# The output chunk of TensorE's step, placed between the scores and the next step's queries

**Profiler page.** The page is one execution under the profiler, slowest core; times in us unless marked ns, Lnnn a source line. Parts: engine busy times, 40 slices in busy tenths (PEclk is TensorE's granted clock), DMA queues, the critical chain, the costliest instruction groups (busy, mean ns, idle before and its releaser), DMA issues.

```text
span 298.3 us, 7467 instructions
## 1 busy us (share of the span) xinstructions
PE 276.0 (93%) x2830; PEld 232.4 (78%) x2830; DVE 225.5 (76%) x573; ACT 228.6 (77%) x430; POOL 106.9 (36%) x141
## 2 busy tenths in 40 slices
PE   7989999999999999999999999998897779999960
PEld 7668778878878787888778878886686679999960
DVE  1889977766778997877899786788877706988970
ACT  4598888888798788879878888986866608888860
POOL 7025211323232422454342145434116410555552
PEclk9999999999999999999999999999999999999995
DMA  6859999990000000000000000000001056566500
GB/s 199 228 156 339 323 273 273 273 240 2 2 3 0 2 0 3 11 10 11 11 0 2 2 10 11 11 9 2 1 2 38 19 170 220 174 220 207 176 32 1
DMA packets 31719, 27.37 MB, mean 92 GB/s; under 512 B 1771, under 2 KB 25270, under 8 KB 31684
## 3 DMA queue, kind: packets, MB, share of 16 engines
q1 hardware_dynamic: 29828, 24.48, 29.7%
q0 software_dynamic: 1248, 2.14, 2.2%
q10 hardware_dynamic: 608, 0.28, 0.4%
HBM read 9.46 MB, written 11.78 MB: 71 GB/s over the span
## 4 chain that ended last, share of the span: by engine, by line
PE 80%; DVE 9%; ACT 4%; issue 3%; DMA 1%; POOL 1%; POOLq 0%; DVEq 0%; SPq 0%; ACTq 0%
PE ps_work L1010 9%; PE ps_scores L1064 8%; PE ps_work L1012 7%; PE ps_work L1011 7%; PE ps_scores L1267 6%; PE ps_scores L1058 6%; PE ps_work L1005 5%; PE ps_ctx L1093 4%; PE ps_ctx L1095 4%; PE ps_ctx L1094 4%; PE ps_scores L1278 3%; PE ps_proj L1278 3%; PE ps_work L1046 3%; PE ps_proj L1010 2%; PE ps_proj L1012 2%
## 5 line engine op out<-in xcount | busy, mean ns | idle before, releaser
L419 POOL TENSOR_SCALAR_AFFINE_SELECT probs<-probs 128x512 f32<-128x512 f32 x64 | 47.3, 762 | 128.0 <-ACT probs L498 127.9
L498 ACT ACTIVATE probs<-ps_scores,log_factor 128x1024 f32<-128x1024 f32 x64 | 54.3, 902 | 15.2 <-PE ps_scores L1058 15.0
L680 DVE TENSOR_TENSOR p_lo<-probs,p_hi 128x1024 f16<-128x1024 f32 x64 | 58.3, 951 | 3.7 <-ACT p_hi L505 3.6
L505 ACT CAST p_hi<-probs 128x1024 f16<-128x1024 f32 x64 | 50.3, 836 | 0.2 <-POOL probs L419 0.2
L1064 PE MATMUL ps_scores<-w2T 64*128 64x256 f32 x256 | 50.2, 389 | 0.0
L1058 PEld LDWEIGHTS ps_scores<-w2T 64*128 64x128 f32 x256 | 35.5, 186 | 13.1 <-issue 11.2
L1093 PEld LDWEIGHTS ps_ctx<-v_hi,p_hi 128*128 128x128 f16 x384 | 34.7, 98 | 11.6 <-issue 8.5
L483 ACT ACTIVATE w2T<-ps_work,small 128x512 f32<-128x512 f32 x64 | 40.7, 696 | 2.4 <-PE ps_work L1012 2.4
L1058 PE MATMUL ps_scores<-w2T 64*128 64x128 f32 x256 | 42.0, 284 | 0.0
L1093 PE MATMUL ps_ctx<-v_hi,p_hi 128*128 128x65 f16 x384 | 38.4, 195 | 2.7 <-DVE p_lo L680 1.3
L1094 PE MATMUL ps_ctx<-v_lo,p_hi 128*128 128x64 f16 x384 | 38.2, 193 | 0.0
(11 more groups left out here) (194 smaller groups left out, 643.7 us busy)
## 6 DMA issues: line engine op xcount, KB each, us to landing
slots<-fill SPq DMA_DIRECT2D x4, 2244.0 KB, 21.3
w1n<-wb SPq DMA_DIRECT2D x23, 259.0 KB
w2n<-in_L_ffn_w_dram SPq DMA_DIRECT2D x1, 2048.0 KB, 15.1
w2n<-slots SPq DMA_DIRECT2D x19, 66.0 KB, 2.2
x_all<-in_L_attn_states_dram SPq DMA_DIRECT2D x1, 768.0 KB, 9.1
wb<-in_L_attn_Wq_dram SPq DMA_DIRECT2D x2, 256.0 KB, 3.7
wb<-in_L_attn_Wk_dram SPq DMA_DIRECT2D x2, 256.0 KB, 4.1
wb<-in_L_attn_Wv_dram SPq DMA_DIRECT2D x2, 256.0 KB, 4.9
```

What stands on the lines that cost most here:

```text
L419: pool.affine_select(out=v, in_=v, compare_op=ALU.is_ge, fill=0.0, base=0, pattern=[[0, 4], [1, P]], channel_multiplier=-1).then_inc(probs ...
L498: act.activation(probs[:, g % 2, cols], ps[:, cols], ACT.Exp, scale=DH ** -0.5, bias=log_factor[:]).then_inc(exp_done, 1)
L505: act.copy(p_hi[:, g % 2, cols], probs[:, g % 2, cols]).then_inc(p_hi_ready, 1)
L680: dve.tensor_tensor(p_lo[:, g % 2, cols], probs[:, g % 2, cols], p_hi[:, g % 2, cols], ALU.subtract).then_inc(probs_ready, 1)
```

**Timings so far.**

- time, median of 3 runs: 299.96 us (299.96 to 300.19)
- the profiled execution's own time: 300.31 us
- its span in the trace: 298.3 us
- TensorE matmul busy: 276.0 us (93%)
- ScalarE busy: 228.6 us (77%)
- VectorE busy: 225.5 us (76%)
- GpSimd busy: 106.9 us (36%)
- TensorE's share of the chain that ended last: 80%
- mean granted TensorE clock: 0.987

**Task.**

```python
# states: 8 x 256 x 128, 16 heads of 64
q, k, v = (proj(Wq, bq), proj(Wk, bk), proj(Wv, bv))   # tanh(states @ W + bias), by heads
alpha = jnp.einsum('bhqd,bhkd->bhqk', q, k) / jnp.sqrt(jnp.float32(d))
alpha = jnp.where(causal, alpha, jnp.finfo(jnp.float32).min)
alpha = jax.nn.softmax(alpha, axis=-1)
ctx = jnp.einsum('bhqk,bhkd->bhqd', alpha, v)
ctx = ctx.transpose(0, 2, 1, 3).reshape(b, s, h * d)
return jnp.tanh(ctx @ Wo + bo)
...
x = _layernorm(x + _L0_attn_ref(x, ...), axis=-1)
x = _layernorm(x + _L0_ffn_ref(x, ...), axis=-1)
```

**Modification.**

`project_out(k - 3)`, the output chunk, is issued directly after `scores(k)` and ahead of `project_qk(k + 1)`; before, it stood after `turn_ctx(k - 2)` and ahead of the values. Nothing else changes: the same matmuls, the same waits inside `project_out`, the same order on the other engines.

```diff
             for k in range(GROUPS):
                 i, s = k % 8, k // 8
                 scores(k)
+                if k >= 3:
+                    project_out(k - 3)
                 if k + 1 < GROUPS:
                     project_qk(k + 1)
                 if k >= 1:
@@ -1201,8 +1203,6 @@
                     contexts(k - 1)
                 if k >= 2:
                     turn_ctx(k - 2)
-                if k >= 3:
-                    project_out(k - 3)
                 for m in value_units(k):
                     if m < GROUPS:
                         project_v(m)
```

**Outcome.** New time over old: 1.0148, so slower.

The changed kernel takes 304.54 us (median of 4 runs, 304.0 to 304.66) against 300.07 us for the kernel before on the same chip: a ratio of 1.0148, 95% interval 1.0131 to 1.0165. That is 4.5 us slower; 304.2 us was predicted. The profiled execution took 304.66 us and spans 302.7 us, 4.4 us more than before.

A forecast was written before the change was run, and what follows sets the result against it. TensorE was taken as the bound in the 32 attention steps, with no work removed. Losses of 2.1 (`tanh_out`) + 1.8 (`low_ctx`) + 0.5 (last block) = 4.4 us; 304.2 us predicted, range 301.2 to 306.2.

The forecast's parts named there:

- Moving the chunk gives nothing back: In the 32 attention steps: the output chunk costs 0.70 us wherever it stands, so moving it gives nothing back in itself.
- The first chunk of a block will wait about 0.7 us for the drain of the last block's output, three times: 2.1 us: At `tanh_out`, slipping 0.70 us to end near 138.0: first output chunk waits about 0.7 us; three blocks, 2.1 us.
- Where VectorE does the layer norm's moments ahead of the low part of the contexts, about 0.6 us each: 1.8 us: At `low_ctx` behind the moments: the new first waiter comes 0.7 us early, waits about 0.6 us net; three blocks, 1.8 us.
- The last block's steps without values may add 0.5 us in the routing: In the last block's aff and rank steps, which carry no values and have less slack: may add 0.5 us.
- The way to a faster kernel that the prediction named, later contexts that absorb waits: Contexts 0.70 us later absorb waits for low probabilities, and drains are early enough: about 298.8 us; faster given 0.06.

**Why the prediction was right.**

The output chunk of a step was moved from behind the transposes to the place right after the scores; 304.2 us was forecast, and 304.54 us measured, 4.5 us slower. The main cause: TensorE has no less to do, and the chunk was what filled the time between TensorE's contexts and those points of the next step that wait for what ScalarE and VectorE make of them. Placed right after the scores, it stands at the first of those points itself: it covers nothing there and is the first to wait. In the whole execution its first matmul waited once before, 0.3 us, and seven times after, 6.0 us in all, part of which took the place of waits that others had. With the chunk put back in nine chosen steps of 29, the kernel took 300.77 us, with 300.20 us for the kernel before beside it: the loss sits in a few steps, and in the rest the move costs next to nothing. The terms of the forecast, 2.1 + 1.8 + 0.5 = 4.4 us, would make 304.4 us on top of the 299.96 us known then; 304.2 us was stated without a word on the difference.

**"Moving the chunk gives nothing back": right.** TensorE's matmuls were busy 276.0 us before and 274.9 us after. The steps without a wait became at most 0.03 us shorter.

**"The first chunk of a block will wait about 0.7 us for the drain of the last block's output, three times: 2.1 us": right in mechanism, a little small.** The three steps took 7.35 us instead of 6.51, 2.5 us in all. ScalarE works through its list in order: the cast of the transposed contexts comes before the high probabilities, a tanh of values and the drain (`tanh_out`), so when the transposes come 0.7 us later, the drain does as well. (The Trainium skill, "TensorE: Matmul & The Clock Gate", under "Architectural detail", has ScalarE's and VectorE's queues as strictly first in, first out. The traces agree: ScalarE sat idle 1.10 us in front of the cast while the drain behind it had all it needed.) Both halves were shown to be needed. With the drain moved forward into that idle time and TensorE's order left as changed, the three steps took 6.5 us again and the kernel 302.07 us. With the chunk moved in these three steps alone, the steps lost 0.14 us each, because nothing had made ScalarE late. That is also the small extra: the forecast took the drain to end where the chunk can begin, but this 0.14 us is lost there already when nothing is late, and 0.14 + 0.70 us is the 0.84 to 0.85 us that each step lost. (The forecast read the cast's wait, 0.50 us, in a row that stands behind the drain; the cast ahead of the drain, which counts, waited 0.52 us.) Nor is the chunk the only one to meet ScalarE's lateness: with these three chunks put back alone, the kernel took 303.15 us, and 0.30 us of each 0.85 us stayed, as a wait of the transposes for a bank that the queries' tanh hadn't drained.

**"Where VectorE does the layer norm's moments ahead of the low part of the contexts, about 0.6 us each: 1.8 us": right in mechanism, too large.** These steps went from 7.62 to 8.04 us, 1.27 us in all. VectorE's way from the contexts' end to that low part (`low_ctx`) is 3.6 us in both kernels, and the chunk, which needs it, waited 0.79 us at its end in two of the steps and 1.72 us in the third, in the last block. The term was too large because the forecast set only 0.1 us of each 0.7 us against it, and more waits already lay in these steps: the queries had stood a little for the same low part, and the contexts for the low probabilities. Before, the contexts of these steps began 0.45, 0.45 and 1.37 us later than in the step ahead, which has no wait; after, 0.86, 0.86 and 1.79 us. So about 0.4 us was new in each. What makes the wait is the missing chunk in the step ahead, not the chunk's own place: with the chunk put back in just the steps that waited, the queries, whose bank needs the same drain, waited 0.8 us instead, and the kernel took 304.81 us. With it put back one step earlier, the steps took 7.45 us and the kernel 302.99 us.

**"The last block's steps without values may add 0.5 us in the routing": a place that was wrong.** The routing steps gave no loss of their own: one lost as its like in the other blocks did, the other became 0.17 us shorter. The 0.72 us at the end came one step later: in the last step TensorE already waited 1.27 us for the low probabilities, and still waits 1.06 us though it has the 0.70 us chunk to do first, since the probabilities slipped as well: ScalarE began the last exponentials 2.17 us into the step instead of 1.62. Nor did the chunk's leaving give anything back behind that, since the wait for the normalised contexts, which it had filled, is now open (0.56 us).

**Not in the sum: step 4, 0.68 us.** It has two chunks of values; the second fills the bank of the transposed contexts, and with the output chunk gone from between it waited 0.57 us for the same low part. With this chunk put back among the nine, the step took 7.34 us, as before. That the total came out nearer than its terms is luck: this miss, the 0.5 us that the other steps gave back, a first term 0.4 us too small and a second 0.5 us too large set each other off. The loop lost 4.7 us by the last step's contexts, and 0.3 us of it came back behind the loop.

**The way to a faster kernel that the prediction named, later contexts that absorb waits, was real but small:** it shows only where the step ahead keeps its filler. With the chunk put back in the step ahead of the three that hold the layer norm's moments, and at the head in these, they took 7.45 us against 7.62 before; with nine chunks put back, 7.34 us.

**What to carry to other kernels.**

In a software pipeline bound by one engine, an item without tight deadlines is filler: before moving it, list for every drain how much work stands between its cause and its first waiter, and count the step where the item leaves as well as the one where it arrives. Look at the steps that differ from the rest (block boundaries, the first steps, the last), since here a move that cost nothing in most of its 29 steps lost 5.2 us in eight of them. And where a step waits, putting back the instruction that waits can just pass the wait to the next one; go one step back and ask what used to cover it.

**What the runs showed of the hardware.**

Behind the loop TensorE waits 1.6 us for the last routing. In the profile of the kernel before, its clock stays at the full 2.4 GHz after that; in the run with nine chunks put back it fell. Table by stretch, first of the kernel before, then of that run (us from the span's start, length, PE, PEld, DVE, ACT and POOL busy with instructions, granted clock, DMA share, GB/s):

```profile
230.00:232.00 2.00, 0.73 (x14) 0.74 (x15) 1.23 (x8) 0.32 (x1) 1.67 (x1) 1.00 0.11 34
232.00:234.00 2.00, 2.00 (x18) 1.64 (x16) 1.83 (x12) 1.78 (x4) 0.00 (x0) 1.00 0.00 0
```

```profile
230.00:232.00 2.00, 0.50 (x11) 0.50 (x12) 1.34 (x9) 0.56 (x2) 1.57 (x1) 0.90 0.11 34
232.00:234.00 2.00, 2.00 (x11) 2.00 (x11) 1.38 (x9) 0.82 (x2) 0.09 (x1) 0.50 0.00 0
234.00:236.00 2.00, 1.73 (x11) 1.50 (x9) 1.41 (x7) 1.97 (x5) 0.26 (x1) 0.74 0.00 0
236.00:238.00 2.00, 1.41 (x13) 1.37 (x14) 1.83 (x9) 2.00 (x5) 1.70 (x2) 1.00 0.11 34
```

A granted clock of 0.50 is the lower level, 1.2 GHz. From the matmul that ends the wait to the next one held up by ScalarE it took 5.09 us here (231.50 to 236.59), and 4.24 us before (231.27 to 235.51): 0.85 us. In the profiles of the eight kernels told of here (the one before, the changed one and six edits) the same stretch took 5.1 us in four and 4.2 us in the other four, the changed kernel among these, with the same wait of 1.6 us ahead of it in all. The order of the loop alone doesn't decide it. Of 13 executions of the kernel before, beside the run with nine chunks back, eight had a mean granted clock of 0.983 or 0.984 and took 300.40 us at the median; the other five had 0.987 to 0.989 and took 299.92 us. The four profiles with the fall have 0.983 or 0.984 as well, and the four without it 0.987 to 0.990, so the fall is likely what parts these executions too, though this is not shown, since they left no trace, and beside the other runs two executions of 18 had 0.992 and yet took 300.4 us. So part of an execution's time was decided behind the loop, and the loop's steps, not the totals, told the mechanisms apart. What tips the clock wasn't tried.
